# Expert feed-forward in 71 planned steps of 256 slots, with indexed weight rows

**Trace summary.** The page is one execution under the profiler, slowest core; times in us unless marked ns, Lnnn a source line. Parts: engine busy times, 40 slices in busy tenths (PEclk is TensorE's granted clock), DMA queues, the critical chain, the costliest instruction groups (busy, mean ns, idle before and its releaser), DMA issues.

```text
span 2326.0 us, 43013 instructions
## 1 busy us (share of the span) xinstructions
PE 2183.0 (94%) x14976; PEld 1804.6 (78%) x14976; DVE 1247.0 (54%) x3029; ACT 975.3 (42%) x1882; POOL 763.9 (33%) x706
## 2 busy tenths in 40 slices
PE   4899999999999984999999999999999999999997
PEld 4566777777767762788898888888888888888886
DVE  6677888888888873344344344433443433443342
ACT  1355655656665553333333333333333333333331
POOL 4233333334333323233322322332333333233232
PEclk9799999999999997999999999999999999999998
DMA  2456676566656552113112122122122112121120
GB/s 78 125 124 129 126 132 130 133 127 135 132 127 126 131 142 69 23 33 78 28 28 78 33 28 74 28 27 74 28 26 71 28 26 71 28 28 20 28 27 9
DMA packets 156096, 168.07 MB, mean 72 GB/s; under 512 B 30194, under 2 KB 135420, under 8 KB 155968
## 3 DMA queue, kind: packets, MB, share of 16 engines
q1 hardware_dynamic: 119824, 132.25, 24.8%
q0 software_dynamic: 36144, 34.09, 9.5%
HBM read 110.60 MB, written 63.21 MB: 75 GB/s over the span
## 4 chain that ended last, share of the span: by engine, by line
PE 76%; DMA 6%; issue 5%; DVE 5%; ACT 3%; POOL 2%; SPq 2%; DVEq 0%; POOLq 0%; ACTq 0%
PE bank L1237 19%; PE bank L1239 18%; PE bank L1238 18%; PE bank L1244 5%; PE bank L1305 5%; PE bank L1276 3%; DMA kst<-parts_rows 3%; PE bank L1293 3%; PE bank L1414 2%; DVE mx L908 1%; SPq L407 1%; PE bank L1232 1%; POOL out_x L600 1%; PE bank L1342 1%; DMA out_x<-ye,tab 1%
## 5 line engine op out<-in xcount | busy, mean ns | idle before, releaser
L1170 DVE TENSOR_TENSOR hid<-sg,bank 128x512 f32<-128x512 f32 x320 | 220.1, 688 | 755.3 <-ACT sg L773 755.3
L1237 PE MATMUL bank<-xeT_hi,w_lo 128*128 128x512 f32 x1280 | 500.1, 391 | 4.5 <-issue 3.0
L1239 PE MATMUL bank<-xeT_hi,w_hi 128*128 128x512 f32 x1280 | 501.6, 392 | 0.0
L1238 PE MATMUL bank<-xeT_lo,w_hi 128*128 128x512 f32 x1280 | 501.2, 392 | 0.0
L600 POOL DMA_INDIRECT out_x<-ye,tab x160 | 251.9, 1575 | 719.2 <-ACT ye L786 615.0
L773 ACT ACTIVATE sg<-bank 128x512 f32<-128x512 f32 x320 | 191.5, 598 | 550.3 <-PE bank L1239 550.3
L676 ACT ACTIVATE probs<-bank 128x512 f32<-128x512 f32 x512 | 298.0, 604 | 224.6 <-PE bank L1293 224.4
L908 DVE TENSOR_REDUCE mx<-bank 128x2 f32<-128x512 f32 x512 | 343.6, 688 | 72.8 <-PE bank L1276 57.3
L1237 PE MATMUL bank<-w_hi,hid_lo 128*128 128x256 f32 x1280 | 362.1, 283 | 0.2 <-DVE hid_lo L1160 0.2
L1238 PE MATMUL bank<-w_lo,hid_hi 128*128 128x256 f32 x1280 | 358.6, 280 | 0.0
L1239 PE MATMUL bank<-w_hi,hid_hi 128*128 128x256 f32 x1280 | 358.5, 280 | 0.0
(11 more groups left out here) (158 smaller groups left out, 2927.7 us busy)
## 6 DMA issues: line engine op xcount, KB each, us to landing
kst<-parts_rows SPq DMA_DIRECT2D x384, 64.0 KB, 2.5
w_raw<-in_L_ffn_W SPq DMA_DIRECT2D x24, 1024.0 KB, 7.2
parts_rows<-qparts SPq DMA_DIRECT2D x32, 384.0 KB, 3.6
parts_rows<-kparts SPq DMA_DIRECT2D x32, 384.0 KB, 2.9
qst<-parts_rows SPq DMA_DIRECT2D x64, 192.0 KB, 3.0
x_tok<-in_x SPq DMA_DIRECT2D x32, 256.0 KB, 6.2
out_x<-x_tok SPq DMA_DIRECT2D x32, 256.0 KB, 7.0
qst<-parts_rows SPq DMA_DIRECT2D x64, 128.0 KB, 3.1
```

What stands on the lines that cost most here:

```text
L1170: dve.tensor_tensor(hid[f % 2][:, :], sg[f % 2][:, :], banks[4 + f % 2][:, :], ALU.mult)\
L1237: pe.matmul(dst, st_lo, mv_hi, start=start, stop=False)
L1238: pe.matmul(dst, st_hi, mv_lo, start=False, stop=False)
L1239: return pe.matmul(dst, st_hi, mv_hi, start=False, stop=stop)
```

**Starting point.**

| | before |
|---|---|
| time, median of 3 runs | 2318.65 us |
| the profiled execution's own time | 2327.65 us |
| its span | 2326.0 us |
| mean granted TensorE clock | 0.979 |
| TensorE matmul busy | 2183.0 us (94%) |
| VectorE busy | 1247.0 us (54%) |
| ScalarE busy | 975.3 us (42%) |
| GpSimd busy | 763.9 us (33%) |
| data moved by DMA | 168.07 MB, mean 72 GB/s |

**Task.**

```python
T, K, E = 8192, 2, 8
cap = max(1, math.ceil(T * K * 1.25 / E))          # 2560 slots for each expert
logits = xf @ Wr
top_v, top_i = jax.lax.top_k(logits, K)
...
oh = experts[:, None] == jnp.arange(E)[None, :]
pos = jnp.sum(jnp.cumsum(oh.astype(jnp.int32), axis=0) * oh, axis=-1) - 1
kept = pos < cap
xe = jnp.zeros((E, cap + 1, D), x.dtype).at[experts, pos_safe].set(xf[tokens])[:, :cap]
h = silu(einsum('ecd,edf->ecf', xe, W1)) * einsum('ecd,edf->ecf', xe, W3)   # D 256, F 1024
ye = einsum('ecf,efd->ecd', h, W2)
out = jnp.zeros((T, D)).at[tokens].add(wk[:, None] * yp)
```

**Change tried.** The second stage becomes 71 steps of 256 slots (16384 / 256 + 7). After routing, VectorE works out on the chip, from the number of tokens of each expert, which expert and which 256-slot group each step takes; groups that hold no token are not visited, and unused steps point at an empty group behind the table. The host lays the three weight matrices of each expert side by side as 128 rows of 24 KB. Each step fetches its rows with one indexed transfer on GpSimd's queue into one of two buffers; where the step two before had the same expert, the index is out of bounds and nothing is moved. The split into high and low parts is done anew in every step. A step has 96 matmuls of 256 columns (gate and up), 4 transposes and 48 matmuls of 256 columns (down). ScalarE, VectorE handle two feature blocks at once, so their tiles stay 512 wide. The rest of the diff renames counters, adds constants and moves waits to the new counts.

```diff
@@ -22,13 +22,17 @@
 CAP = -(-T * TOPK * 5 // (4 * NE))
 C = D // P
 FC = F // P
-BLK = 512
+BLK = 256
 JT = BLK // P
-NBLK = CAP // BLK
+EBLK = CAP // BLK
+STEPS = T * TOPK // BLK + NE - 1
+UNROLL = 4
+PAIRS = FC // 2
 PIECES = 6
 PIECE = 3 * C * F // PIECES
-assert NBLK * BLK == CAP and S == D == C * P
-CONSTANTS = 9
...
@@ -138,10 +143,33 @@
...
         xeT_hi = sb("xeT_hi", [P, C, BLK], F32R)
         xeT_lo = sb("xeT_lo", [P, C, BLK], F32R)
-        sg = [sb(f"sg{p}", [P, BLK]) for p in (0, 1)]
-        hid = [sb(f"hid{p}", [P, BLK]) for p in (0, 1)]
+        sg = [sb(f"sg{p}", [P, 2, BLK]) for p in (0, 1)]
+        hid = [sb(f"hid{p}", [P, 2, BLK]) for p in (0, 1)]
         hid_hi = sb("hid_hi", [P, FC, BLK], F32R)
         hid_lo = sb("hid_lo", [P, FC, BLK], F32R)
-        ye = sb("ye", [P, JT, D])
+        ye = [sb(f"ye{p}", [P, JT, D]) for p in (0, 1)]
         banks = [pb(f"bank{n}") for n in range(8)]
...
+        def half_of(s, p):
+            return Count(s.first // 2) if s.i is None else Count((s.first - p) // 2, UNROLL // 2, s.i)
+        def exists(s, ahead_by):
+            return s.i is not None or 0 <= s.first + ahead_by < STEPS
+        def steps_of(eng, step):
+            groups = STEPS // UNROLL
+            for s in range(UNROLL):
+                step(Count(s), s)
+            with eng.Fori(1, groups) as i:
+                for j in range(UNROLL):
+                    step(Count(j, UNROLL, i), j)
+            for s in range(groups * UNROLL, STEPS):
+                step(Count(s), s % UNROLL)
...
                 sp.dma_start(y_rows[bass.ds((t * S).value, S), :].rearrange("(c p) d -> p c d", p=P), y_tok[:, :, :])\
                     .then_inc(y_out, 16)
-            def load_expert(e):
-                for n, src in enumerate((w1, w3)):
-                    sp.dma_start(w_raw[:, n, :].rearrange("p (c f) -> p c f", c=C),
-                                 src[bass.ds(e.value, 1), :, :].rearrange("e (c p) f -> p (e c) f", p=P))\
-                        .then_inc(w_raw_in, 16)
-                sp.dma_start(w_raw[:, 2, :].rearrange("p (c d) -> p c d", c=FC),
-                             w2[bass.ds(e.value, 1), :, :].rearrange("e (c p) d -> p (e c) d", p=P))\
-                    .then_inc(w_raw_in, 16)
+            def load_first_expert():
+                sp.dma_start(w_raw[0][:, :, :].rearrange("p n f -> p (n f)"), w_rows[0:P, :]).then_inc(w_first_in, 16)
...
             def last():
-                with sp.Fori(1, NE) as i:
-                    e = Count(0, 1, i)
-                    met = ahead(sp, e * PIECES)
-                    sp.wait_ge(const_ready, CONSTANTS)
-                    sp.wait_ge(w_lo_ready, met)
-                    load_expert(e)
+                pass
             slots_of(sp, pro, slot, last)
...
+            def pick_group(s, j):
+                met = ahead(pool, s * 16)
                 pool.wait_ge(const_ready, CONSTANTS)
                 pool.wait_ge(tab_in, met)
-                for j in range(JT):
+                pool.tensor_copy(group_now[j % 2][:, :], group_row[:, bass.ds(s.value, 1)]).then_inc(group_picked, 1)
+            def fetch_table(s, j):
+                met = ahead(pool, s)
+                added = ahead(pool, (s - 3) * (JT * 16))
+                pool.wait_ge(const_ready, CONSTANTS)
+                pool.wait_ge(group_picked, met)
+                if not (s.i is None and s.first < 4):
+                    pool.wait_ge(adds_out, added)
+                pool.indirect_dma_start(
+                    out=tab[j % UNROLL][:, :, :].rearrange("p j w -> p (j w)"), out_offset=None, in_=slot_groups,
+                    in_offset=bass.IndirectOffsetOnAxis(ap=group_now[j % 2][:, 0:1], axis=0),
+                    bounds_check=TABLE_ROWS // JT - 1, oob_is_err=False).then_inc(tab_in, 16)
+            def fetch_tokens(s, j):
+                b = j % 2
+                met = ahead(pool, s * 16 + 16)
+                pool.wait_ge(const_ready, CONSTANTS)
+                pool.wait_ge(tab_in, met)
+                for t in range(JT):
                     pool.indirect_dma_start(
-                        out=xe[b][:, j, :], out_offset=None, in_=y_rows,
-                        in_offset=bass.IndirectOffsetOnAxis(ap=tab[b][:, j, 0:1].bitcast(U32), axis=0),
+                        out=xe[b][:, t, :], out_offset=None, in_=y_rows,
+                        in_offset=bass.IndirectOffsetOnAxis(ap=tab[j % UNROLL][:, t, 0:1].bitcast(U32), axis=0),
                         bounds_check=T - 1, oob_is_err=False).then_inc(xe_in[b], 16)
...
+            def pick_weight(s, j):
+                met = ahead(pool, loads_before(s, j % 2) * 16)
+                pool.wait_ge(const_ready, CONSTANTS)
+                pool.wait_ge(w_raw_in[j % 2], met)
+                pool.tensor_copy(weight_now[j % 2][:, :], weight_row[:, bass.ds(s.value, 1)])\
+                    .then_inc(weight_picked, 1)
+            def fetch_weights(s, j):
+                b = j % 2
+                met = ahead(pool, s)
+                split = ahead(pool, (s - 1) * PIECES)
+                pool.wait_ge(const_ready, CONSTANTS)
+                pool.wait_ge(weight_picked, met)
+                if not (s.i is None and s.first < 2):
+                    pool.wait_ge(w_lo_ready, split)
+                pool.indirect_dma_start(
+                    out=w_raw[b][:, :, :].rearrange("p n f -> p (n f)"), out_offset=None, in_=w_rows,
+                    in_offset=bass.IndirectOffsetOnAxis(ap=weight_now[b][:, 0:1], axis=0),
+                    bounds_check=NE * P - 1, oob_is_err=False).then_inc(w_raw_in[b], 16)
+            def add(s, j):
+                met = ahead(pool, s + 1)
+                added = ahead(pool, s * (JT * 16))
                 pool.wait_ge(const_ready, CONSTANTS)
                 pool.wait_ge(ye_act, met)
-                pool.wait_ge(ye_dve, (nb + 1).value)
-                for j in range(JT):
+                pool.wait_ge(ye_dve, met)
+                if not (s.i is None and s.first == 0):
+                    pool.wait_ge(adds_out, added)
+                for t in range(JT):
                     pool.indirect_dma_start(
-                        out=out_rows, out_offset=bass.IndirectOffsetOnAxis(ap=tab[b][:, j, 0:1].bitcast(U32), axis=0),
-                        in_=ye[:, j, :], in_offset=None, bounds_check=T - 1, oob_is_err=False,
+                        out=out_rows,
+                        out_offset=bass.IndirectOffsetOnAxis(ap=tab[j % UNROLL][:, t, 0:1].bitcast(U32), axis=0),
+                        in_=ye[j % 2][:, t, :], in_offset=None, bounds_check=T - 1, oob_is_err=False,
                         compute_op=ALU.add).then_inc(adds_out, 16)
...
-                            fetch(at(i, j + 1), (j + 1) % 2)
-                        add(at(i, j), j % 2)
-                        met = ahead(pool, (at(i, j) + 1) * (JT * 16))
-                        pool.wait_ge(const_ready, CONSTANTS)
-                        pool.wait_ge(adds_out, met)
-                with pool.Fori(0, NE // 2 - 1) as i:
-                    blocks(i, True)
-                blocks(NE // 2 - 1, False)
+                fetch_tokens(Count(0), 0)
+                pool.wait_ge(rows_planned, 2)
+                pick_weight(Count(1), 1)
+                fetch_weights(Count(1), 1)
+                pick_group(Count(1), 1)
+                fetch_table(Count(1), 1)
+                fetch_tokens(Count(1), 1)
+                def step(s, j):
+                    if exists(s, 2):
+                        pick_group(s + 2, j + 2)
+                        fetch_table(s + 2, j + 2)
+                        pick_weight(s + 2, j + 2)
+                        fetch_weights(s + 2, j + 2)
+                    if exists(s, -1):
+                        add(s - 1, j - 1)
+                    if exists(s, 2):
+                        pool.wait_ge(xeT_filled, (s + 1).value)
+                        fetch_tokens(s + 2, j + 2)
+                steps_of(pool, step)
+                add(Count(STEPS - 1), STEPS - 1)
             slots_of(pool, pro, slot, last)
...
+            def split_high(s, j, n):
+                b = j % 2
+                if s.i is None and s.first == 0:
+                    act.wait_ge(w_first_in, 16)
+                else:
+                    act.wait_ge(w_raw_in[b], (loads_before(s, b) * 16 + 16).value)
+                if n == 0 and not (s.i is None and s.first < 2):
+                    act.wait_ge(down_filled, ((s - 1) * JT).value)
+                act.activation(piece(w_hi[b], n), piece(w_raw[b], n), ACT.Copy).then_inc(w_hi_ready, 1)
...
+            def hidden_high(s, f):
+                act.wait_ge(h_ready, (s * PAIRS + (f + 1)).value)
+                act.activation(hid_hi[:, 2 * f:2 * f + 2, :], hid[f % 2][:, :, :], ACT.Copy).then_inc(h_hi_ready, 1)
+            def gate(s, f):
+                act.wait_ge(gate_filled, (s * PAIRS + (f + 1)).value)
```

(316 more changed lines are left out.)

97 lines of the change are left out of this document (23 added, 74 removed).

**Predicted.** The prediction took TensorE to set the expert stage's pace and summed 2319 - 154 (fewer slots) + 21 (VectorE) + 10 (first weights) + 7 (later experts) - 3 (tail) = 2200 us, between 2165 and 2260.

**Outcome.** Change in run time: -5.7%.

The changed kernel takes 2186.31 us, the median of 4 runs (2185.19 to 2187.0), against 2318.15 us before (4 runs, 2315.4 to 2323.72). The ratio is 0.9428, with a 95% interval of 0.9415 to 0.9441: 132 us, or 5.7%, less.

The account below looks back on a forecast made before the run.

Parts of the forecast that it names:

- TensorE alone sets the pace of the expert stage: Expert stage: TensorE's matmuls were said to start back to back while the other engines wait for it.
- 40 blocks of 34.2 us become 71 steps of 17.1 us, 154 us less: Expert stage: 1366 us of blocks become 1212 us of steps, since 11% of the slots are no longer visited.
- the 0.115 us for a 256-column matmul: Length of a 256-column matmul, read from two between 1303.74 and 1303.97 and used for 144 matmuls a step.
- A matmul of half the width takes half the time, with no penalty: Expert matmuls: cost follows the columns, 0.23 us for 512 and 0.115 us for 256, without a weight-load penalty.
- 0.3 us for each step, 21 us, since VectorE has little slack: Gate and up: VectorE has 2.6 us of work per 2.8 us of matmuls, so 21 us in all was allowed.
- 10 us for the first step's wait for the second step's weights: First expert step: ScalarE splits the second step's weights before its first silu; of some 17 us, 10 counted as new.
- 7 us for later experts: Weight fetches of later experts, issued more than a step ahead: 1 us each, 7 us in all.
- 3 us less at the end: Tail of the kernel: two scatter-adds fewer in the last step, about 3 us less.
- The strongest way to a slower kernel: In-order splits, waiting for late weight rows or each other, stretch steps to 20 us, about 2400 us; slower had chance 0.06.

**Why the prediction was right, and where a step of it was off.**

Predicted were 2200 us, between 2165 and 2260, and 2186.3 us were measured. The main cause of the outcome is that fewer slots are worked on, at nearly the same TensorE time for each: 18176 in place of 20480. With the plan made to visit all slots, and everything else of the change kept, the kernel took 2346.5 us, 160 us more than the changed kernel and 26 us more than the old one. The nine steps left out are the gain; the rest of the change costs a part of it back. The traces of the old kernel and of this one tell where the 26 us lie: with all slots the expert stage is 44 us longer, while it starts 10.4 us sooner and the end after it is 7.1 us shorter.

The parts of the prediction, one by one:

- *TensorE alone sets the pace of the expert stage.* Right. After the first step its wait list names no wait of an expert step, and all steps from the second on take 17.57 to 17.64 us.
- *40 blocks of 34.2 us become 71 steps of 17.1 us, 154 us less.* The form was right, one size was off. A block measured 34.29 us, but a step 17.60, so the term is 40 x 34.29 - 71 x 17.60 = 122 us. The missing 0.5 us for each of 71 steps is 36 us. The step that failed is the 0.115 us for a 256-column matmul, read from two neighbouring starts of the old kernel. In the changed kernel it is (17.60 - 0.44) / 144 = 0.119 us, with 0.44 us for the transposes. The block that those two starts come from already showed a longer time (second and last start of its 512-column and of its 256-column matmuls):

```profile
1280.98 0.40 PE L1238 MATMUL bank<-xeT_lo,w_hi 128*128 128x512 f32 x1
...
1302.52 0.39 PE L1239 MATMUL bank<-xeT_hi,w_hi 128*128 128x512 f32 x1
...
1303.74 0.28 PE L1238 MATMUL bank<-w_lo,hid_hi 128*128 128x256 f32 x1
...
1314.81 0.28 PE L1239 MATMUL bank<-w_hi,hid_hi 128*128 128x256 f32 x1
```

Each pair is 94 matmuls apart: 21.54 / 94 = 0.229 us and 11.07 / 94 = 0.118 us. With 0.118 a step would have been put at 144 x 0.118 + 0.5 = 17.5 us.
- *A matmul of half the width takes half the time, with no penalty.* Too simple. In that block of the old kernel two 256-column matmuls take 0.236 us where one of 512 takes 0.229, 3% more. In the changed kernel gate and up use the narrow form too. Both kernels stream the same columns when all slots are visited, and 80 steps of 17.60 us are 1408 us where 40 blocks were 1372: the narrow form costs 36 us, or 2.7%.
- *0.3 us for each step, 21 us, since VectorE has little slack.* Wrong, it is zero. VectorE is busy 75% of the time, 13.2 us of a 17.6 us step, and with nearly all the repeated splits taken out the kernel took 2185.1 us, against 2186.3.
- *10 us for the first step's wait for the second step's weights.* The mechanism was right, the size was about 7 us. The trace shows the wait in one row each of GpSimd, ScalarE and TensorE: the fetch is issued at 915.51, its first split starts at 927.32, and TensorE, which had two pairs of feature blocks to go on with, waits 4.92 us until 931.06.

```profile
915.51 1.02 POOL L670 DMA_INDIRECT w_raw<-in_L_ffn_W,weight_now  x1 [0.87 <-POOL weight_now L658]
...
927.32 1.06 ACT L822 ACTIVATE w_hi<-w_raw 128x1024 fp32r<-128x1024 f32 x1 [9.29 <-DMA w_raw<-in_L_ffn_W,weight_now]
...
931.06 0.58 PE L1406 MATMUL bank<-xeT_hi,w_lo 128*128 128x256 f32 x1 [4.92 <-DVE hid L1272]
931.44 0.42 PE L1407 MATMUL bank<-xeT_lo,w_hi 128*128 128x256 f32 x1
...
935.28 0.38 PE L1407 MATMUL bank<-xeT_lo,w_hi 128*128 128x256 f32 x1
```

After this idle time TensorE runs at the lower of its two clock levels (1.2 GHz) for a while: the last two rows are 18 matmuls apart, 0.213 us each in place of 0.119, and the granted clock from 931 to 938 us is 0.68 on average. That costs about another 1.8 us, which the prediction did not name.
- *7 us for later experts.* Zero. Even with 3 MB fetched in every step the kernel took 2186.3 us.
- *3 us less at the end.* It was 9.0 us by the traces. Two scatter-adds fewer are 3.7 us of it, since the last adds of the old kernel start 1.86 us apart. The rest is not explained by a run; the change also drops GpSimd's wait for its last adds to land.
- *Not foreseen:* the experts start 10.3 us sooner. In the old kernel SyncE loads the second expert's 3 MB just ahead of the last table entries and first tokens; with that load held back alone, the old kernel took 2313.3 us, 7.4 less.

So 2200 us lay 14 us above the measured time because several errors offset one another: the gain was taken 32 us too large, and against it stood about 31 us of allowances that were not needed (21, 3 and 7) and 16 us at the start and the end that were not counted. That the total came so close is luck; it says little here about the single terms. The strongest way to a slower kernel, late weights or in-order splits that stretch the step to 20 us, did not come about: no step after the first took longer than 17.64 us, also when every step fetched its rows.

The Trainium skill, "DMA: Bandwidth & Descriptors", section "Issuing engines are not separate DMA queues", says that transfers started by different engines run on the same 16 DMA engines and interleave. The traces agree: with the load from SyncE held back, GpSimd's wait for its table entries fell from 7.58 to 2.09 us.

What remains open is why a 256-column matmul takes 0.118 to 0.120 us in the changed kernel, and 0.113 to 0.120 in different blocks of the old one. The splits and the DMA traffic are ruled out: without the first and with three times the second, the 8410 matmuls of a 1000 us window stayed 8410. The traces do show that it goes with the weight buffer in use. In the old kernel the blocks of the experts in one buffer average 0.113 to 0.118 us, those in the other all 0.120; in the changed kernel, where the buffers alternate from step to step, the averages alternate between 0.1186 and 0.1198. Whether the buffer's place or something that alternates with it is the cause was not tested.

**What to carry to other kernels.**

When one engine runs without a gap, count what that engine must process; a finer grain pays if it leaves out more work than the smaller tiles cost in pace (here 11.25% of the slots against 2.7%), and other engines may repeat work, up to their slack, for nothing. Take the length of an instruction that enters a sum ten thousand times from as long a row of starts as the trace has: some 4 ns a matmul were 36 us, and 3 of the 4 stood in the old kernel's trace, in the block that was read. At a change of stage look at what transfers go out just ahead of the one that is waited for, whichever engine sends them.

**What the runs showed of the hardware.**

Three times the DMA traffic, 66 to 207 GB/s over the same window, left TensorE's pace and the kernel's time as they were, in one run. 128 rows of 24 KB by one indexed transfer landed in 11.3 us (median of the kernel that fetches in every step), which is 3.15 MB / 11.3 us = 278 GB/s; plain transfers of 1 MB in the old kernel, three issued together, took up to 13.8 us. A fetch whose indices are all out of bounds is not free for GpSimd: its instruction takes the same 1.02 us, and 2.1 us pass until it is signalled.

The Trainium skill, "TensorE: Matmul & The Clock Gate", section "Back-to-back issue gap", gives 262 cycles for 256 columns at 2.4 GHz as the isolated gap of one matmul, an estimate of 109 ns. Here, at a granted clock of 1.00 and with both operands split from float32, the steady spacing in the changed kernel was 118 to 120 ns; the measurement decides.
